# Order of the waits ahead of one instruction: transposes, second MLP products, key, query, value and rotary items

## The diff under test

At seven kinds of places the order of the wait calls ahead of one instruction is changed. No wait is added or taken away, and no work, buffer or item moves.

```diff
--- before.py
+++ after.py
@@ -714,12 +714,13 @@
                     mm.then_inc(max_full, 1)
                 elif name == "TR":
                     slot, n = SLOT[item[1:]], EXP_USE[item]
-                    take_exp(n)
                     for j, t in enumerate(tiles):
                         if shared(item[1:]):
                             pe.wait_ge(*((xhat_ready, SCALED[item[1:]]) if j == 0 else (xhat_pool, SHARED_NO[item[1:]] + 1)))
                         else:
                             pe.wait_ge(xhat_ready, SCALED[item[1:]] - len(tiles) + j + 1)
+                        if j == 0:
+                            take_exp(n)
                         mm = pe.transpose(exp_bank(n)[:, j * P:(j + 1) * P], xhat(slot, t), ident[:, :])
                     mm.then_inc(exp_full, 1)
                     if k == 0:
@@ -791,13 +792,14 @@
                     n = MAX_USE[item]
                     chunks = CHUNKS["W1" + name[2:]]
                     _, w2 = mlp_weights(name, layer, b)
-                    if name != "W2" or (name, layer) in GATE_OF:
-                        pe.wait_ge(folded, FOLD_NO[k] + 1)
-                    take_max(n)
                     for tt, t in enumerate(tiles):
                         for j in range(chunks):
                             if tt == 0:
                                 pe.wait_ge(*read_by_act(("W1" + name[2:], k, h, j)))
+                            if (tt, j) == (0, 0):
+                                take_max(n)
+                                if name != "W2" or (name, layer) in GATE_OF:
+                                    pe.wait_ge(folded, FOLD_NO[k] + 1)
                             mm = pe.matmul(max_bank(n)[:, tt * D:(tt + 1) * D], hid(k, j)[:, t * P:(t + 1) * P], w2[:, j * D:(j + 1) * D],
                                            start=(j == 0), stop=(j == chunks - 1))
                     mm.then_inc(max_full, 1)
@@ -818,10 +820,10 @@
                     hc, m, j = k, h, c
                     q, b = hc // 2, (hc // 2) % NB
                     if m == 0 and hc % 2 == 0:
+                        pe.wait_ge(*((stacked_q[b], q_rows_copied(q)) if q > 0 else (first_q, 16 * len(PARTS_Q))))
+                        pe.wait_ge(stacked_k[b], STACK_K * (q // NB + 1))
                         if q < NB:
                             pe.wait_ge(ones_set[b], 16)
-                        pe.wait_ge(stacked_k[b], STACK_K * (q // NB + 1))
-                        pe.wait_ge(*((stacked_q[b], q_rows_copied(q)) if q > 0 else (first_q, 16 * len(PARTS_Q))))
                     elif m == 0 and q == 0:
                         pe.wait_ge(stacked_q[b], q_rows_copied(q))
                     score_for_max(hc, m, j).then_inc(max_full, 1)
@@ -900,6 +902,7 @@
                 elif name == "TR":
 
                     slot, n = SLOT[item[1:]], EXP_USE[item]
+                    act.wait_ge(exp_full, n + 1)
                     if layer == 0:
                         act.wait_ge(mod_ready, 1)
                         sh, sc = modv[:, 0, b:b + 1], modv[:, 1, b:b + 1]
@@ -910,17 +913,16 @@
                             sh, sc = vec[:, V_ZERO:V_ZERO + 1], vec[:, V_LN2:V_LN2 + 1]
                         else:
                             sh, sc = modv[:, column, b:b + 1], modv[:, column + 1, b:b + 1]
-                    act.wait_ge(exp_full, n + 1)
                     act.activation(hT(slot)[:, cols], exp_bank(n)[:, 0:width], ACT.Identity, bias=sh, scale=sc).then_inc(exp_read, 1)
                 elif name in ("K", "Q"):
                     n = EXP_USE[item]
                     col = (V_BK if name == "K" else V_BQ)[layer]
+                    act.wait_ge(exp_full, n + 1)
                     if (name, k) == ("Q", 1):
                         for hh in range(2):
                             act.wait_ge(first_split[hh], 3)
                     elif k > 0:
                         act.wait_ge(split_k if name == "K" else split_q, 3 * (SPLIT_K_NO if name == "K" else SPLIT_Q_NO)[k - 1, WHOLE if k <= NB else h] + 3)
-                    act.wait_ge(exp_full, n + 1)
                     if (name, k) == ("Q", 0):
                         first_query(0)
                     else:
@@ -1095,9 +1097,9 @@
                 elif name in ("RK", "RQ"):
                     m, n = 0 if name == "RK" else 1, MAX_USE[item]
                     earlier = (SPLIT_K_NO if m == 0 else SPLIT_Q_NO)[k - 1, WHOLE if k <= NB else h]
-                    dve.wait_ge(split_k if m == 0 else split_q, 3 * earlier + 3)
                     sin = rot1[:, b, 0, cols] if layer == 1 else rot2[:, 0, cols]
                     dve.wait_ge(max_full, FULL[n])
+                    dve.wait_ge(split_k if m == 0 else split_q, 3 * earlier + 3)
                     if (k, h) == (NB, 0):
                         dve.wait_ge(sincos, 1)
                         dve.wait_ge(late_in, LATE)
```

## The computation

```python
# layers 0, 1, 2 (modulation by the condition; no gate in layer 2)
h = layernorm(x) * scale1 + shift1
Q, K, V = h @ Wq + bq, h @ Wk + bk, h @ Wv + bv      # 16 heads of 8
Q, K = rotary(Q), rotary(K)                          # layers 1 and 2
x = x + gate1 * (softmax(Q K^T * s) V @ Wo + bo)
h = layernorm(x) * scale2 + shift2
x = x + gate2 * (gelu(h @ W1 + b1) @ W2 + b2)
# layer 3: x += gate * masked(two MLPs, 128 wide), then x += gate * MLP(256 wide)
```

## Where the time went without the edit

| what | us |
|---|---|
| median of three runs | 367.51 |
| the profiled execution's own time | 367.5 |
| its span in the profile | 365.7 |
| PE (TensorE) busy | 357.3 (98%) |
| DVE (VectorE) busy | 321.6 (88%) |
| ACT (ScalarE) busy | 314.4 (86%) |
| the chain that ended last | PE 85%, DVE 8%, ACT 2%, issue 2% |
| L914 (ACT, reads the transposes): idle before it, until PE was done | 4.9, 5 times |
| L927 (ACT, keys and queries): the same | 2.3, 4 times |
| L945 (ACT, values): the same | 0.9, 2 times |
| L1105 (DVE, rotary term): the same | 1.1, 4 times |
| L801 (second MLP products): weight load idle before it, put down to issue | 1.8, 8 times |

### One profiled run, no edit

How to read it: one execution, slowest core, us unless ns; L and a number is a source line. 1 busy time by engine, 2 the same in 40 slices (tenths; PEclk the granted TensorE clock), 3 DMA queues, 4 the chain that set the end, 5 groups by cost and what they waited for, 6 DMA issues and landing times.

```text
span 365.7 us, 10402 instructions
## 1 busy us (share of the span) xinstructions
PE 357.3 (98%) x3703; PEld 204.1 (56%) x3704; DVE 321.6 (88%) x769; ACT 314.4 (86%) x632; POOL 186.6 (51%) x290
## 2 busy tenths in 40 slices
PE   8989999999999999999999999999999999999996
PEld 4635444556555555655467555465545564557985
DVE  6399999999999899899998999999899999974573
ACT  5305789999999899889999898999899999998874
POOL 5396899935797024781404880227750113014883
PEclk9999999999999999999999999999999999999999
DMA  7720437310024000024000033000050000000001
GB/s 239 222 54 19 131 88 181 98 60 2 6 64 115 2 3 2 2 54 127 3 2 3 6 90 88 5 2 2 1 154 24 3 2 4 3 4 0 3 3 57
DMA packets 17187, 17.64 MB, mean 48 GB/s; under 512 B 2460, under 2 KB 15454, under 8 KB 17120
## 3 DMA queue, kind: packets, MB, share of 16 engines
q1 hardware_dynamic: 15840, 16.19, 16.0%
q10 hardware_dynamic: 1296, 0.79, 0.9%
HBM read 6.62 MB, written 0.52 MB: 20 GB/s over the span
## 4 chain that ended last, share of the span: by engine, by line
PE 85%; DVE 8%; ACT 2%; issue 2%; POOL 1%; ACTq 1%; POOLq 0%; DVEq 0%
PE pv_ps L855 23%; PE max_ps L668 14%; PE exp_ps L677 13%; PE exp_ps L788 8%; PE max_ps L801 8%; DVE mx L1168 6%; PE exp_ps L637 4%; PE exp_ps L723 2%; PE max_ps L637 2%; PE pv_ps L647 2%; PE exp_ps L840 2%; PE max_ps L658 2%; PE exp_ps L658 1%; PE max_ps L759 1%; ACT probs L980 1%
## 5 line engine op out<-in xcount | busy, mean ns | idle before, releaser
L1168 DVE TENSOR_REDUCE mx<-max_ps 128x1 f32<-128x512 f32 x384 | 242.5, 682 | 7.0 <-PE max_ps L668 5.8
L980 ACT ACTIVATE probs<-exp_ps 128x512 f32<-128x512 f32 x384 | 199.6, 603 | 16.1 <-PE exp_ps L677 14.9
L668 PE MATMUL max_ps<-k_stack,q_stack 64*128 64x512 bf16 x384 | 107.9, 382 | 1.1 <-DMA k_stack<-parts 0.5
L855 PE MATMUL pv_ps<-probs,v_ones 128*32 128x256 f32 x1536 | 102.6, 385 | 0.0
L677 PE MATMUL exp_ps<-q_stack,k_stack 64*128 64x256 bf16 x768 | 97.3, 271 | 0.1
L1187 POOL TENSOR_SCALAR var_eps<-mv 128x2 f32<-128x2 f32 (+2 forms) x33 | 6.6, 199 | 136.3 <-DVE mv L1016 135.6
L855 PEld LDWEIGHTS pv_ps<-probs,v_ones 128*32 128x32 f32 x1536 | 41.7, 109 | 35.0 <-issue 11.0
L677 PEld LDWEIGHTS exp_ps<-q_stack,k_stack 64*128 64x128 bf16 x768 | 40.9, 94 | 29.7 <-ACT probs L980 10.8
L668 PEld LDWEIGHTS max_ps<-k_stack,q_stack 64*128 64x128 bf16 x384 | 31.0, 93 | 40.2 <-DVE mx L1168 27.4
L788 PE MATMUL exp_ps<-hT,w 128*128 128x256 f32 x96 | 27.1, 400 | 0.0
L1188 POOL TENSOR_TENSOR rstd<-var_eps,half 128x2 f32<-128x2 f32 (+2 forms) x33 | 23.4, 709 | 2.7
(11 more groups left out here) (129 smaller groups left out, 479.0 us busy)
## 6 DMA issues: line engine op xcount, KB each, us to landing
k_stack<-parts SPq DMA_DIRECT2D x36, 128.0 KB, 2.5
q_stack<-parts SPq DMA_DIRECT2D x30, 128.0 KB
w<-in_w_dram SPq DMA_DIRECT2D x4, 448.0 KB, 3.8
w<-in_w_dram SPq DMA_DIRECT2D x4, 256.0 KB, 2.9
w<-in_ada_dram SPq DMA_DIRECT2D x1, 896.0 KB, 5.0
w<-in_rows_dram SPq DMA_DIRECT2D x1, 832.0 KB, 7.0
q_stack<-mrows SPq DMA_DIRECT2D x48, 4.0 KB
x<-in_x_dram SPq DMA_DIRECT2D x2, 256.0 KB, 3.2
```

Source lines behind the costliest of these rows:

```text
L668: return pe.matmul(max_bank(n), half(q_stack, b, pair, j)[:, t * P:(t + 1) * P], half(k_stack, b, pair, j), start=True, stop=True)
L855: mm = pe.matmul(pv_ps[32 * j:32 * j + 32, cols_of(g // 2)], v_ones[:, b, kt, 4 * g + j, :], probs[:, (4 * i + j) % RING_P, cols_of(of_two ...
L980: act.activation(probs[:, tile % RING_P, :], exp_bank(e), ACT.Exp, scale=SCORE_SCALE[hc // 2 // NB]).then_inc(exp_read, 1)
L1168: dve.tensor_reduce(mx[:, G % 2, 0, t, j, 1, pair % 2:pair % 2 + 1], max_bank(n), AX_X, ALU.max).then_inc(max_read, 1)
```

## Expected

TensorE was taken to bound the kernel (busy 357.3 of 365.7 us). Links at the end, 0.21 us, plus other readers, 0.2 us, with nothing for TensorE, made about 0.4 us: 367.1 us predicted, range 366.3 to 367.9.

## Timing with the edit

About level: a run takes 0.36% less time than it did.

| | before | after |
|---|---|---|
| median of 14 runs, us | 367.38 | 366.66 |
| span of the profiled execution, us | 365.7 | 364.1 |
| ratio, 95% interval | 1 | 0.9964 (0.9946 to 0.9981) |

0.36% is about 1.3 us (interval 0.7 to 2.0 us). The ratio is not the quotient of the two medians; these lie 0.7 us apart here and 0.3 us in the second series, at the small end of either interval. The change is a small gain, larger than the 0.4 us forecast, and its size is known only roughly.

The account below looks back on a forecast made before the run.

Parts of the forecast that it names:

- two links of the chain: At L914 the late wait, called second, cost 0.09 us; at L1131, called first, 0.02 us; saving about 0.07 us each.
- TensorE's own waits: Idle before transposes on TensorE (3.0 us, 10 times) is weight-load idle, mostly under running matmuls; counted as nothing.
- the last 20 us: End of the chain: late waits put first save 3 x 0.07 = 0.21 us.
- The three links: Two reads like L914, at 348 and 350 us, and one transpose in the last 20 us; 0.07 us each.
- The readers earlier on: L914, L927, L945, L1105 idled for TensorE 15 times, at most 1.05 us; a fifth counted, 0.2 us.
- The way to slower: At transposes the bank wait, often last, moves off the instruction: 368.3 us; slower by over 0.2% had chance 0.11.

Follow-up runs that it names:

- the second series: The unaltered changed kernel measured again beside the kernel before: ratio 0.9977 (0.9948 to 1.0007), median 367.16 against 367.45 us.

## Review

### Why the prediction was right in its mechanism and too small in its sum

The main cause of the measured gain is where a late wait stands: such steps make up about 0.6 us of it, and most of the rest follows from them or from the copies. The first wait called ahead of an instruction rides on it; every later one becomes a waiting instruction of its own. Moving the late one to the front cut the time from release to start from 84 to 25 ns at the reads of the transposes, from 93 to 24 ns at the rotary term and from 105 to 43 ns at late transposes, while untouched exponentials stayed at 23 ns. With the late wait called last at 368 exponentials of the changed kernel, the time from release to start rose there from 23 to 82 ns and the kernel took some 4 us longer, the larger part of it because loads of ScalarE's function table then stood behind the wait. The prediction read this off two links of the chain (0.09 against 0.02 us) and priced it at 0.07 us; measured it is 0.06 to 0.07 us. The Trainium skill, page "Perfetto Trace Analysis", section "Identifying Dependency Chains", says that instructions waiting on several engines may have EventSemaphore instructions put ahead of them with the further conditions. The traces agree, with 0.06 us as the price of meeting the late condition there.

Two terms of the sum failed. TensorE's own waits, those at the start of score products among them, were put at nothing and gave about 0.3 us; and the last 20 us were counted as links alone, 0.21 us, and gave 0.34 us.

**The last 20 us, counted as three links or 0.21 us.** This term was too small: 0.34 and 0.33 us in two traces of the changed kernel, from 335 us to the end. The three links gave what was counted: 0.06 us at the read near 348 us and 0.12 us at the transpose and the read near 350 us. Further steps (342, 355 and 358 us) were caught up again or lost by 359 us. What nobody had counted is a mask multiplication on VectorE. In the kernel before it started 0.10 us behind an addition on GpSimd and took 0.50 us (VectorE's timeline, then GpSimd's):

```profile
351.52 0.50 DVE L1094 TENSOR_TENSOR work<-work,mask_words 128x128 f32<-128x128 f32 x1
```

```profile
351.42 0.46 POOL L1202 TENSOR_TENSOR xg<-xg,x 128x128 f32<-128x128 f32 x1
```

In the changed kernel it starts 4 ns ahead of that addition and takes 0.28 us:

```profile
350.13 0.28 DVE L1096 TENSOR_TENSOR work<-work,mask_words 128x128 f32<-128x128 f32 x1
```

```profile
350.13 0.58 POOL L1204 TENSOR_TENSOR xg<-xg,x 128x128 f32<-128x128 f32 x1
```

With the new order at the readers of ScalarE and VectorE alone it started 45 ns behind that addition and took 0.56 us:

```profile
351.63 0.56 DVE L1094 TENSOR_TENSOR work<-work,mask_words 128x128 f32<-128x128 f32 x1
```

```profile
351.58 0.46 POOL L1202 TENSOR_TENSOR xg<-xg,x 128x128 f32<-128x128 f32 x1
```

Just there the changed kernel gets ahead by another 0.21 us, in both of its traces. With the readers alone, and with TensorE's products alone, the multiplication took 0.56 us and this gain is missing, which is one reason why the parts don't add up to the whole. No run moved this multiplication alone, so that the order of the two starts is the reason is read from the traces and not tested. The Trainium skill, page "GPSIMD Engine Reference", section "Specifications", lists GpSimd's SBUF interfaces as shared with VectorE, with contention when VectorE has two SBUF inputs. The multiplication has two, and the trace agrees with 0.28 us where it started first and 0.50 to 0.56 us where the addition did.

**The readers earlier on, of whose at most 1.05 us a fifth was counted (0.2 us).** With the new order at the readers alone (ratio 0.9995, 0.9975 to 1.0015), the trace gained 0.54 us from 97 us on, of which some 0.3 us are left when the copies that were quicker by chance are taken off, and only 0.08 us of it lies behind 335 us. So this term was about right, if anything a little low.

**TensorE's waits, counted as nothing.** This step failed most plainly. The waits at transposes save 0.06 us where tokens are late. The reordered wait at the start of score products, which the prediction did not price, saves 0.07 us at each of three starts (the first weight load starts 42 instead of 60 ns after the last query copy has landed, and the second 72 instead of 126 ns after the first), 0.2 us in all. With this wait alone in the new order the ratio was 0.9987 (0.9977 to 0.9997).

**The way to slower, that the wait for the bank is the late one at transposes.** It hardly came. The prediction took it from a row that put the idle time before five transposes down to ScalarE's reading of the bank. That row names only the wait that the weight load itself carried. At two of the five (260.9 and 303.4 us, over half of the row's time) the tokens came last, 105 ns ahead of the start, while the bank had been free for 353 and 445 ns. Only at one, near 76 us, did the bank come last by a small margin: the load started 75 ns after it before, and 106 and 104 ns after it in the two traces of the changed kernel, a loss of 0.03 us.

**What the measured ratios contain besides.** From 97 us on, the first trace of the changed kernel gained 1.87 us and the second 0.87 us. The 1.0 us between them, in one and the same kernel, arises at the copies of keys and queries between 160 and 200 us: one key copy took 0.6 us to issue in the first and 1.68 us in the second, as a fetch of TensorE's instructions fell on it. Since the two traces are of one kernel, that is chance. Near 217 us it may not be: the slow copy took 0.93 and 0.97 us in the two traces of the changed kernel and 1.19 to 1.30 us in four traces of kernels with the old order in whole or in part. The fetch began 0.36 to 0.38 us ahead of the copy in those with the new order at TensorE's products, and 0.1 to 0.15 us ahead in the others. The lead does not settle it: with the new order at TensorE's products alone it was 0.37 us as well, and the copy still took 1.23 us, as the fetch itself took 1.20 us instead of 0.93. This is worth up to 0.3 us and the prediction had nothing of it.

Together: readers 0.3, starts of score products 0.2, transposes about 0.1, the multiplication 0.2 and the copy near 217 us up to 0.3 us, 0.8 to 1.1 us. Both measured intervals (0.9964, 0.9946 to 0.9981, and 0.9977, 0.9948 to 1.0007) hold that. Whether the 0.3 us near 217 us recur in every run of the changed kernel is left open by two traces.

The traces compare the changed kernel, with TensorE's granted clock at 0.5 (1.2 GHz) from 17.9 to 21.3 us, with one trace of the kernel before that had no such drop, so the sum holds from 97 us on. Runs can be compared at the same mean granted clock. At 0.995 the median was 367.00 against 367.45 us in the second series (7 and 9 runs), and with parts of the change alone 367.61 (readers), 367.86 (TensorE's products) and 367.65 us (starts of score products) against 368.05 us: 0.4, 0.2 and 0.4 us. At 1.00 the second series shows no gain (367.28 against 367.10 us, 3 and 9 runs). The steps stand in every trace with the new order; the size of the gain in the whole kernel, between 0.3 and 1.3 us by these measures, stays uncertain.

### What to carry to other kernels

Call first, ahead of each instruction, the wait that ends last: it is worth 0.06 us wherever the engine really stands waiting and the path goes through it, and much more ahead of a ScalarE function change, where a late wait called second holds the table load back (1.3 and 1.5 us lost at two of them). For the sum, price every place that the edit touches, those of the busiest engine too: the starts of score products, which had no term, gave as much as all the links at the end. And look at what a row can name before a wait is put down to an engine by it. And before a gain of half a per cent is explained from two traces, take a second trace of the same kernel: here the two differed by 1.0 us.

### What the runs showed of the hardware that was not expected

- TensorE's instructions are fetched in 30 transfers of 16 KB on queue 8, those near the copies 0.9 to 1.2 us long. A key or query copy (128 KB, 0.60 us to issue) whose issue falls on one is mostly held until 0.3 to 0.4 us after its end, and takes 0.8 to 1.7 us. The first copy of a row of copies was not held (0.59 us each time). The Trainium skill, page "Runtime: NRT & Kernel Launch", section "Instruction fetch mechanics", says that each engine's sequencer refills its memory in blocks of 16 KiB by its own DMA queue, at a cost mostly hidden. The block size agrees on queue 8 (16,384 bytes each), while the 21 fetches on queue 14 are of 8,192 bytes; there the measurement decides; the cost was hidden from TensorE but not from SyncE's copies, and through them it reached the score products.
- An automatic table load stands behind separate waiting instructions and ahead of a wait that rides on the activation: idle time of 1.82 and 2.13 us before two of ten loads in the one kernel, 0.02 us in the other.
- Two instructions of VectorE and GpSimd that start within 50 ns of each other: the one that starts first is the fast one (VectorE 0.28 or 0.56 us, GpSimd 0.46 or 0.58 us, from two pairs in each case).
